# Output product of the half chunk worked ahead: from rounded parts instead of fp32; the very last store on ScalarE's queue

## The chip, the cores and the metric

The kernel runs on one core of one Trainium2 chip. The metric is the device time in microseconds (us). Its engines are named as in the profile: PE is TensorE's matmuls, PEld its weight loads, DVE is VectorE, ACT is ScalarE, POOL is GpSimd, and SP is SyncE, which here only issues DMAs. SPq and ACTq are DMA issues by SP and by ScalarE.

## The reference

The input `u` is (8, 256, 128) in fp32: eight sequences of 256 tokens, 128 features. A long-convolution attention layer is followed by a gated feed-forward layer, and each is added to its input and normalized per token:

```
x = layernorm(u + attention(u))
h = silu(x W1 * s1) * (x W2 * s2)       # 128 -> 512
h = gelu(h H1 * t1)                     # 512 -> 512, exact gelu
h = gelu(h H2 * t2)                     # 512 -> 512
x = layernorm(x + (h W3) * s3)          # 512 -> 128
```

The feed-forward weights W1, W2, H1, H2, W3 hold only -8, 0 and 8, and all the scales are fp32 vectors. The change concerns the product with W3, the sum with x and the second layernorm, for the tokens that come last.

## The kernel before

The 2048 tokens are cut into four chunks of 512 (4 tiles of 128 tokens). In the feed-forward part the hidden layer lies transposed, 512 features as 4 blocks (`KB`) of 128 partitions by 512 tokens.

**Rounded parts.** PE multiplies fp32r operands in one pass, and these hold only rounded numbers. The weights lose nothing by that, so they are stored once (`wr`). A hidden block is stored as two fp32r tensors: `hi` on ScalarE writes the rounded block (L565), `lo` on VectorE writes what rounding left out (L685). Each product with a 128x128 weight block is then two matmuls, one per part (L879). Eight matmuls give one output block: four feature blocks, two parts.

**Order of work.** Four strings (`PE_ORDER`, `DVE_ORDER`, `ACT_ORDER`, `POOL_ORDER`) write out what each engine does, in that order, with the PSUM banks behind `@`. Every engine works its list strictly in turn, and waits are on semaphore counts that are derived from the lists. The names that matter here:

- `hid l c ob`: layer l of chunk c, output block ob, 8 matmuls of 512 tokens. `act` is its gelu on ScalarE into a ring buffer, then `hi` and `lo`.
- `hidh h ob`: the same product of the second 512-layer for half h (256 tokens) of the last chunk 3, 8 matmuls of 256 tokens. `acth h ob` is its gelu, written in full fp32 into `last` (L571; the trace shows the tile as toep, whose room it uses).
- `down u`: product with W3 for unit u, 8 matmuls; `z` (L581) scales it by s3, 128 rows being the output features; `ztr` (L924) transposes it back to tokens by rows.
- `downt h part`: the other form of the same product for a half of chunk 3: tokens come out as rows at once, with the fp32 gelu tile as the weight operand and `w3s` (W3 times s3) as the moving one, all in fp32 (L916). For half 1, part k takes feature block k of both tiles (2 matmuls, 4 records); for half 0, parts 0 to 3 are tile 0 and parts 4 to 7 tile 1 (8 matmuls, 16 records).
- `zres u`: adds the product to the tokens (L708 for a whole chunk, L701 tile by tile for chunk 3). `zbn u`: statistics, BATCH_NORM_STATS2 (L716) and _AGGREGATE (L719). `zrs u` on GpSimd: 1/sqrt(variance) in two instructions (L406, L408). `zroot u`, `zrec u`: the same by ScalarE (L589) and VectorE (L724). `nrm1 u`: the normalization, one instruction per tile (L734). Then SP stores the unit (L382).

**Units.** Units 0, 1 and 2 are the chunks 0, 1 and 2. Chunk 3 is units 4 (its tiles 2 and 3, that is half 1, which is worked ahead), 3 (tile 0) and 5 (tile 1). Units 0, 1, 2 and 4 get their root from GpSimd, units 3 and 5 from ScalarE and VectorE. Stores leave in the order of `nrm1`: 0, 1, 2, 4, 3, 5. At the end SP waits for all six (L149).

The waits that matter: `down` waits, before the pair of matmuls for feature block k, for `lo` of block k. `ztr` waits for `z`, `zres` for the product, and each list behind a waiting instruction stands still.

Of the kernel before, what the change touches and what calls it, by code (L numbers as in the profile page):

```python
# [5 lines left out]
F32 = mybir.dt.float32  # L6
# [31 lines left out]


UNITS = ((0, 0, CT), (1, 0, CT), (2, 0, CT), (3, 0, 1), (3, CT // 2, CT), (3, 1, 2))  # L40
TOLD = {3: (0, 3), 4: (1, 3), 5: (0, 7)}
HW = CW // 2
LAST = CHUNKS - 1


SLOT = {(0, 0): 0, (1, 0): 1, (2, 0): 0, (0, 1): 1, (1, 1): 0, (2, 1): 1,
        (0, 2): 0, (0, 3): 2, (1, 2): 1, (1, 3): 0, (2, 2): 2}

BEFORE = {(2, 0): (0, 0), (0, 1): (1, 0), (1, 1): (2, 0), (2, 1): (0, 1), (0, 2): (1, 1), (1, 2): (2, 1),
          (1, 3): (0, 2), (2, 2): (0, 3)}  # L50

# [12 lines left out]
    @0; hid 2 1 1 @6; hid 2 1 2 @7; hid 2 1 3 @5; x1tr 3 @2; up 2 0 @41; up 2 1 @03; down 1 @6; up 2 2 @75; up 2  # L66
    3 @14; ztr 1 @0; up 3 0 @36; up 3 1 @25; up 3 2 @71; up 3 3 @40; hid 1 2 0 @3; hid 1 2 1 @6; hid 1 2 2 @2;
    hid 1 2 3 @5; hid 1 3 0 @1; hid 1 3 1 @7; hid 1 3 2 @3; hid 1 3 3 @0; hid 2 2 0 @4; hid 2 2 1 @6; hid 2 2 2
    @2; hid 2 2 3 @5; hidh 0 0 @1; hidh 1 0 @7; down 2 @3; downt 1 0 @04; hidh 1 1 @6; ztr 2 @2; hidh 1 2 @5;
    downt 1 1; hidh 1 3 @1; downt 1 2; hidh 0 1 @7; downt 1 3; hidh 0 2 @3; hidh 0 3 @6; downt 0 0 @25;  # L70
    downt 0 1-7
"""
DVE_ORDER = """
    qkve 0-1; kk; qkve 2-3; mul 0 3; mul 0 1-2; mulx 0 2; mul 0 0; mulx 0 1; mulx 0 3; qkve 4-8; mulx 0 0; qkve
# [7 lines left out]
    qy 3 6; ys 3 6; qy 3 7; w3s; ys 3 7; zres 0; zbn 0; nrm1 0; lo 1 1 0-2; res 3; lo 1 1 3; bn 3; x1l 2; lo 2 1  # L82
    0-3; gate 0 2 0-1; x1l 3; gate 0 2 2; lo 0 2 0; gate 0 2 3; zres 1; gate 0 3 0; lo 0 2 2; zbn 1; lo 0 3 0;
    gate 0 3 1-2; nrm1 1; gate 0 3 3; lo 0 3 2; lo 1 2 0-2; lo 1 3 0; lo 1 2 3; lo 1 3 1-3; lo 2 2 0-3; zres 2;
    zbn 2; nrm1 2; zres 4; zbn 4; nrm1 4; zres 3; zbn 3; zres 5; zbn 5; zrec 3;
    nrm1 3; zrec 5; nrm1 5
"""
ACT_ORDER = """
# [6 lines left out]
    2 0; act 0 2 3; hi 0 2 1; act 0 3 0; hi 0 2 2-3; act 0 3 1; hi 0 3 0; act 0 3 2-3; act 1 2 0; hi 0 3 1-3; hi  # L95
    1 2 0; act 1 2 1-2; hi 1 2 1; act 1 2 3; hi 1 2 2; act 1 3 0; hi 1 3 0; hi 1 2 3; act 1 3 1; hi 1 3 1; act 1
    3 2; hi 1 3 2; act 1 3 3; hi 1 3 3; act 2 2 0; hi 2 2 0; act 2 2 1; hi 2 2 1; act 2 2 2; hi 2 2 2; act 2 2
    3; hi 2 2 3; acth 0 0; acth 1 0; z 2; acth 1 1-3; acth 0 1-3; zroot 3;
    zroot 5
"""  # L100
POOL_ORDER = """
# [23 lines left out]
def build(nc, a):  # L125
# [23 lines left out]
    with ExitStack() as ctx:  # L149
# [161 lines left out]
        acts = [s[1:] for s in act_steps if s[0] == "act"]  # L311
        place = {b: n for n, b in enumerate(acts)}

        def ring_of(b):
            return ring[:, place[b] % RING, :]

        def tiles(c):
            return tok[:, c, 0, :].rearrange("p (b e) -> p b e", b=CT)
# [23 lines left out]
        @block.sync  # L342
        def _(sp):
            for i, (lo, hi) in enumerate(XT_PIECES):
                if i == 0:

                    sp.dma_start(wx[:, 0:3 * P + hi * P], a["first"]).then_inc(loaded["xT0"], 16)
                else:
                    sp.dma_start(xT[:, lo:hi, :], a["xT"][:, lo:hi, :]).then_inc(loaded[f"xT{i}"], 16)
                if i == 1:  # L350
                    sp.dma_start(spec[:, 0:3 * L + 2], a["spec"]).then_inc(loaded["spec"], 16)
                if i == 2:
                    sp.dma_start(idft[:], a["idft"]).then_inc(loaded["idft"], 16)
            for t, name in ((woT, "woT"), (scales, "scales"), (s3, "s3")):
                sp.dma_start(t[:], a[name]).then_inc(loaded["small"], 16)
            for t, name in ((bo, "bo"), (s3_row, "s3_row")):
                sp.dma_start(t[:], a[name].partition_broadcast(P)).then_inc(loaded["small"], 16)
            for i in range(SEGS):
                sp.dma_start(w[:, i * SEG:(i + 1) * SEG], a["w"][:, i * SEG:(i + 1) * SEG])\
                    .then_inc(loaded[f"w{i}"], 16)  # L360
            def toeplitz(i, far):

                lo = P * far
                rows = bass.AP(tensor=lags_out, offset=QH * i * (P - 1 + L) + lo, ap=[[1, P], [P - 1 + L, QH], [1, P]])
                sp.dma_start(toep[:, QH * i:QH * (i + 1), lo:lo + P], rows)\
                    .then_inc(loaded[f"far{i}" if far else f"toep{i}"], 16)

            sp.wait_ge(lags_stored, 16)
            for i in range(4):
                toeplitz(i, 0)  # L370
            for c in range(CHUNKS):

                full(sp, ("fwd", c, 0))
                full(sp, ("fwd", c, 1))
                sp.dma_start(tiles(c), a["x"][c]).then_inc(loaded[f"x{c}"], 16)
                if c == 1:
                    for i in range(4):
                        toeplitz(i, 1)
            for u in [s[1] for s in dve_steps if s[0] == "nrm1"]:
                c, lo, hi = UNITS[u]  # L380
                sp.wait_ge(norm1_ready, norm1_tiles(u))
                sp.dma_start(a["out"][c][:, lo:hi, :], tiles(c)[:, lo:hi, :]).then_inc(stored, 16)  # L382
            sp.wait_ge(stored, 16 * len(UNITS))
# [77 lines left out]
        def _(act):  # L461
# [5 lines left out]
            for s in act_steps:  # L467
# [78 lines left out]
                elif s[0] == "hi":  # L546
                    layer, c, ob = b = s[1:]
                    if layer == 0:
                        act.wait_ge(gate_ready, nth["gate", 0, c, ob])
                    else:  # L550
                        act.wait_ge(act_ready, nth[("act",) + b])
                    slot, old = SLOT[layer, c], BEFORE.get((layer, c))
                    if old is None:

                        if slot == 2:
                            act.wait_ge(made["head"], upto("head", 2))
                        elif slot == 1:
                            act.wait_ge(addx_ready, max(nth["addx", 3, r, 2] for r in (0, 1)))
                        else:
                            full(act, ("inv", 2, 1))  # L560
                    elif old[0] < 2:
                        act.wait_ge(made["hid"], max(nth["hid", old[0] + 1, old[1], o] for o in range(KB)))
                    else:
                        act.wait_ge(made["down"], max(nth["down", u] for u, x in enumerate(UNITS) if x[0] == old[1]))
                    nc.scalar.activation(hidden[slot][:, 0, ob, :], ring_of(b), ACT.Copy).then_inc(hi_ready, 1)  # L565
                elif s[0] == "acth":
                    _, half, ob = s
                    src = full(act, ("hidh", half, ob))
                    act.wait_ge(made["head"], upto("head", LAST))
                    cols = slice(half * HW, (half + 1) * HW)  # L570
                    nc.scalar.activation(last[:, ob, cols], src[:, cols], ACT.Gelu, scale=scales[:, 3, ob:ob + 1])\  # L571
                        .then_inc(last_ready, 1)
                elif s[0] == "z":
                    u = s[1]
                    _, lo, hi = UNITS[u]
                    src = full(act, ("down", u))
                    if u < 2:
                        full(act, ("inv", 3, 1))
                    else:
                        full(act, ("ztr", u - 2))  # L580
                    nc.scalar.activation(z[:, u % 2, lo * P:hi * P], src[:, lo * P:hi * P], ACT.Copy,  # L581
                                         scale=s3[:, 0:1]).then_inc(z_ready, 1)
                elif s[0] == "zroot":
                    u = s[1]
                    c, lo, hi = UNITS[u]
                    act.wait_ge(mv1_ready, zbn_tiles(u))
                    if nth[s] == 1:
                        act.wait_ge(const_ready, 6)
                    nc.scalar.activation(rstd[:, 1, c, 0, lo:hi], mv[:, 1, c, lo:hi, 1], ACT.Sqrt, bias=eps[:, 0:1])\  # L589
                        .then_inc(root_ready, 1)  # L590


        @block.vector
        def _(dve):
# [3 lines left out]
            for s in dve_steps:  # L598
# [82 lines left out]
                elif s[0] == "lo":  # L681
                    b = s[1:]
                    dve.wait_ge(hi_ready, nth[("hi",) + b])
                    t = hidden[SLOT[b[:2]]]
                    v.tensor_tensor(t[:, 1, b[2], :], ring_of(b), t[:, 0, b[2], :].bitcast(F32), ALU.subtract)\  # L685
                        .then_inc(lo_ready, 1)
                elif s[0] == "w3s":
                    dve.wait_ge(made["head"], upto("head", LAST))
                    dve.wait_ge(loaded["small"], 16 * SMALL)
                    for i in range(SEGS):  # L690
                        dve.wait_ge(loaded[f"w{i}"], 16)
                    v.tensor_tensor(w3s, w[:, NW - KB * P:].rearrange("p (k e) -> p k e", k=KB),
                                    s3_row[:].unsqueeze(1).broadcast_to([P, KB, P]), ALU.mult).then_inc(w3s_ready, 1)
                elif s[0] == "zres" and UNITS[s[1]][0] == LAST:
                    u = s[1]
                    _, lo, hi = UNITS[u]
                    half, part = TOLD[u]
# [41 lines left out]
        def _(pe):  # L739
            def into(s, which=0):  # L740

                before = previous[s, which]
                if before:
# [30 lines left out]
                    elif old[0] == "down":  # L774
                        pe.wait_ge(z_ready, nth[("z",) + i])
                    elif old[0] == "ztr":
                        pe.wait_ge(zres_ready, zres_no(i[0]))
                    elif old[0] == "hidh":
                        pe.wait_ge(last_ready, nth[("acth",) + i])
                    elif old[0] == "downt":  # L780
                        pe.wait_ge(zres_ready, zres_no((5, 4)[i[0]]))
                return psum[:, bank[s][which], :]

            def attention(s):
# [236 lines left out]
```

## Time and profile before

| what | us |
|---|---|
| median of 3 runs (lowest, highest) | 173.25 (172.97, 173.73) |
| the profiled execution | 173.3 |
| its span in the trace | 171.5 |
| PE busy | 164.6 (96% of the span) |
| DVE busy | 124.8 (73%) |
| ACT busy | 101.2 (59%) |
| POOL busy | 78.9 (46%) |
| last `down 2` matmul ends, the last engine instruction ends | 157.28, 168.95 |

The span starts and ends a little inside the measured time; 173.3 - 171.5 = 1.8 us lie outside it. Start times in a timeline are counted from the span's start. A row of the timeline with "x8" merges eight instructions; its length runs from the start of the first to the end of the last. The record of one matmul overlaps the next, so the step from matmul to matmul is read from groups. The chain of work that ended last gives each step only the time that it added.

### The profile page before, as it was taken

How to read it: one execution, taken by the hardware profiler on the slowest of the kernel's cores; microseconds unless marked ns; L12 is line 12 of the kernel's file. 1: busy time of each engine (PE TensorE's matmuls, PEld its weight loads, DVE VectorE, ACT ScalarE, POOL GpSimd, SP SyncE). 2: the span in 40 equal slices, each digit the busy share in tenths (PEclk: the TensorE clock that was granted, in tenths of full speed). 3: DMA queues.
4: the chain of work that ended last, by engine and by line, in shares of the span. 5: the costliest groups of instructions: out<-in, count | busy, mean ns of one | idle time of the engine just before them, and what ended most of it. 6: DMA issues, size and time to landing. Idle time of an engine off the chain costs nothing.

```text
span 171.5 us, 2546 instructions
## 1 busy us (share of the span) xinstructions
PE 164.6 (96%) x792; PEld 131.9 (77%) x792; DVE 124.8 (73%) x259; ACT 101.2 (59%) x166; POOL 78.9 (46%) x88
## 2 busy tenths in 40 slices
PE   7899998999999999999999999999999999999990
PEld 2677575657988875888888888888888888889990
DVE  0349999999999997992535989674469984431573
ACT  2260699011115319655469994777999988674361
POOL 2007699999998994990200542204007640000220
PEclk9999999999999999999999999999999999999999
DMA  4999994011000000000000000010000100000022
GB/s 122 303 297 423 301 287 135 0 24 41 0 0 4 0 0 0 2 0 4 0 0 2 0 4 0 0 61 0 4 0 2 59 4 0 0 0 4 0 69 65
DMA packets 8271, 9.51 MB, mean 55 GB/s; under 512 B 896, under 2 KB 6208, under 8 KB 8256
## 3 DMA queue, kind: packets, MB, share of 16 engines
q1 hardware_dynamic: 7968, 9.06, 16.7%
q10 hardware_dynamic: 288, 0.25, 0.5%
q8 instruction: 9, 0.15, 0.5%
q14 instruction: 6, 0.05, 0.1%
HBM read 8.23 MB, written 1.07 MB: 54 GB/s over the span
## 4 chain that ended last, share of the span: by engine, by line
PE 73%; DVE 8%; POOL 6%; DMA 4%; issue 3%; ACT 3%; ACTq 1%; POOLq 0%; DVEq 0%
PE psum L879 42%; PE psum L839 13%; PE psum L838 6%; POOL xs_b L428 4%; DMA kd<-in_kd 4%; PE psum L824 3%; DVE prod_a L626 2%; PE psum L811 2%; PE psum L855 2%; DVE tok L734 1%; PE psum L804 1%; POOL rstd L408 1%; DVE stats L716 1%; DVE xs_a L626 1%; PE psum L924 1%
## 5 line engine op out<-in xcount | busy, mean ns | idle before, releaser
L879 PE MATMUL psum<-hidden,wr 128*128 128x512 f32 (+1 forms) x312 | 67.6, 372 | 0.0
L879 PEld LDWEIGHTS psum<-hidden,wr 128*128 128x128 f32 x312 | 54.2, 188 | 9.7 <-POOL hidden L446 0.2
L685 DVE TENSOR_TENSOR hidden<-ring,hidden 128x512 fp32r<-128x512 f32 x36 | 27.0, 763 | 23.3 <-ACT hidden L565 23.3
L545 ACT ACTIVATE ring<-psum,scales 128x512 f32<-128x512 f32 x44 | 29.8, 687 | 18.8 <-PE psum L879 18.4
L565 ACT ACTIVATE hidden<-ring 128x512 fp32r<-128x512 f32 x44 | 26.7, 629 | 2.7 <-DVE ring L679 2.2
L440 POOL TENSOR_TENSOR kv<-tok,k 128x512 f32<-128x512 f32 x16 | 16.7, 1069 | 19.1 <-PE psum L839 16.8
L645 DVE TENSOR_REDUCE y<-qy 128x64 f32<-128x512 f32 x32 | 20.7, 670 | 0.1
L636 DVE TENSOR_TENSOR qy<-psum,tok 128x512 f32<-128x512 f32 x32 | 20.7, 673 | 0.0
L446 POOL TENSOR_TENSOR hidden<-ring,hidden 128x512 fp32r<-128x512 f32 x8 | 11.8, 1483 | 18.7 <-ACT hidden L565 18.7
L839 PE MATMUL psum<-kv,toep 128*128 128x256 f32 x64 | 19.0, 379 | 0.0
L406 POOL TENSOR_SCALAR rstd<-mv 128x4 f32<-128x4 f32 (+1 forms) x8 | 2.2, 278 | 33.8 <-DVE mv L719 27.4
L879 PE MATMUL psum<-x1T,wr 128*128 128x512 f32 x64 | 17.1, 406 | 0.2 <-ACT k L495 0.2
L879 PEld LDWEIGHTS psum<-x1T,wr 128*128 128x128 f32 x64 | 11.7, 188 | 2.9 <-ACT k L495 0.7
L839 PEld LDWEIGHTS psum<-kv,toep 128*128 128x128 f32 x64 | 12.2, 190 | 1.7
L679 DVE SCALAR_TENSOR_TENSOR ring<-psum,scales,ring 128x512 f32<-128x512 f32 x16 | 11.6, 743 | 2.1 <-ACT ring L545 2.1
L611 DVE TENSOR_TENSOR tok<-psum,bqkv 128x384 f32<-128x384 f32 x16 | 8.0, 546 | 6.3 <-PE psum L804 6.3
L495 ACT ACTIVATE k<-psum 128x512 f32<-128x512 f32 x4 | 2.4, 592 | 15.8 <-PE psum L824 15.8
L545 ACT ACT_TABLE_LOAD x8 | 10.3, 1283 | 0.1
L804 PE MATMUL psum<-wx,xTb 128*128 128x256 f32 x32 | 9.7, 384 | 0.0
L838 PE MATMUL psum<-kv0a,toep 128*128 128x256 f32 x32 | 9.5, 379 | 0.0
L838 PE MATMUL psum<-kv0b,toep 128*128 128x256 f32 x32 | 9.5, 379 | 0.0
L440 POOL TENSOR_TENSOR kv0a<-tok,k 128x512 f32<-128x512 f32 x8 | 9.2, 1182 | 0.0
(96 smaller groups left out, 238.5 us busy)
## 6 DMA issues: line engine op xcount, KB each, us to landing
w<-in_w SPq DMA_DIRECT2D x4, 704.0 KB, 8.8
toep<-lags_out SPq DMA_DIRECT2D x8, 256.0 KB, 5.6
tok<-in_x SPq DMA_DIRECT2D x4, 256.0 KB, 3.3
wx<-in_xT SPq DMA_DIRECT2D x3, 256.0 KB, 6.1
out_x<-tok SPq DMA_DIRECT2D x3, 256.0 KB, 2.0
spec<-in_spec SPq DMA_DIRECT2D x1, 385.0 KB, 5.9
wx<-in_first SPq DMA_DIRECT2D x1, 320.0 KB, 4.3
bqkv<-in_bqkv ACTq DMA_DIRECT2D x1, 192.0 KB, 4.4
```

What stands on the lines that cost most here:

```text
L440: g.tensor_tensor(kv_of(c, p).rearrange("p (n j i) -> p n j i", j=NH, i=NH), vs, ks, ALU.mult)\
L446: g.tensor_tensor(t[:, 1, b[2], :], ring_of(b), t[:, 0, b[2], :].bitcast(F32), ALU.subtract)\
L545: nc.scalar.activation(ring_of(b), src, func, scale=scale).then_inc(act_ready, 1)
L565: nc.scalar.activation(hidden[slot][:, 0, ob, :], ring_of(b), ACT.Copy).then_inc(hi_ready, 1)
L636: v.tensor_tensor(qy[:, n % 2].rearrange("p (n j i) -> p n j i", j=NH, i=NH), src.rearrange("p (n j i) -> p n j i", j=NH, i=NH), qs, ALU.m ...
L645: v.tensor_reduce(y[:, c % 2, :, p * PW:(p + 1) * PW], qy[:, n % 2].rearrange("p (b m n) -> p b m n", b=CT, m=PW), AX.X, ALU.add)\
L679: v.scalar_tensor_tensor(out=ring_of(b), in0=src, scalar=scales[:, 1, ob:ob + 1], in1=ring_of(b), op0=ALU.mult, op1=ALU.mult).then_inc(gat ...
L685: v.tensor_tensor(t[:, 1, b[2], :], ring_of(b), t[:, 0, b[2], :].bitcast(F32), ALU.subtract)\
L804: nc.tensor.matmul(out[:, 0:2 * P], xTb[:, t, :], wqkv[:, 0:2 * P], start=True, stop=True)\
L838: nc.tensor.matmul(head(out), t[:, P:], head(kv_of(c - HALF, p)), start=True, stop=False)
L839: ins = nc.tensor.matmul(head(out), t[:, 0:P], head(kv_of(c, p)), start=(c < HALF), stop=True)
L879: ins = nc.tensor.matmul(out, wt, xt, start=(i == 0), stop=(i == len(todo) - 1))
```

## The change

1. Unit 4 (half 1 of chunk 3) leaves the `downt` form (it is taken out of `TOLD`). Its four gelu blocks stay in `last`, and four new `hi 2 3 k` (ScalarE) and four new `lo 2 3 k` (VectorE), of 256 tokens each, write the rounded parts into slot 1 of the hidden buffers (columns `HW` to `CW`). One `down 4` (8 fp32r matmuls of 256 tokens), one `z 4` (256 wide) and one `ztr 4` (2 transposes) take the place of the 4 `downt 1 k` (8 fp32 matmuls), and one 256-wide `zres 4` that of two of 128.
2. The order on PE behind `hid 2 2` is new: `hidh 1 0`, `hidh 1 1`, `down 2`, `hidh 1 2`, `ztr 2`, `hidh 1 3`, `hidh 0 0` to `0 2`, `down 4`, `hidh 0 3`, `ztr 4`, `downt 0 0-7`. ScalarE and VectorE have their new steps at the places given in the diff.
3. The store of unit 5, the last one, is issued by ScalarE's queue behind `zroot 5`, no longer by SP.

```diff
-TOLD = {3: (0, 3), 4: (1, 3), 5: (0, 7)}
+TOLD = {3: (0, 3), 5: (0, 7)}
...
-        (0, 2): 0, (0, 3): 2, (1, 2): 1, (1, 3): 0, (2, 2): 2}
+        (0, 2): 0, (0, 3): 2, (1, 2): 1, (1, 3): 0, (2, 2): 2, (2, 3): 1}
...
-          (1, 3): (0, 2), (2, 2): (0, 3)}
+          (1, 3): (0, 2), (2, 2): (0, 3), (2, 3): (1, 2)}
...
-    zbn 2; nrm1 2; zres 4; zbn 4; nrm1 4; zres 3; zbn 3; zres 5; zbn 5; zrec 3;
+    zbn 2; lo 2 3 0-1; nrm1 2; lo 2 3 2-3; zres 4; zbn 4; nrm1 4; zres 3; zbn 3; zres 5; zbn 5; zrec 3;
     nrm1 3; zrec 5; nrm1 5
...
-    3; hi 2 2 3; acth 0 0; acth 1 0; z 2; acth 1 1-3; acth 0 1-3; zroot 3;
+    3; hi 2 2 3; acth 1 0; z 2; hi 2 3 0; acth 1 1; hi 2 3 1; acth 1 2; hi 2 3 2; acth 1 3; hi 2 3 3;
+    acth 0 0-1; z 4; acth 0 2-3; zroot 3;
     zroot 5
...
+        def cut_of(b):
+
+            return slice(HW, CW) if b[:2] == (2, LAST) else slice(0, CW)
+
         def ring_of(b):
-            return ring[:, place[b] % RING, :]
+            return last[:, b[2], HW:] if b[:2] == (2, LAST) else ring[:, place[b] % RING, :]
...
-            for u in [s[1] for s in dve_steps if s[0] == "nrm1"]:
+            for u in [s[1] for s in dve_steps if s[0] == "nrm1"][:-1]:
...
+                    elif b[:2] == (2, LAST):
+                        act.wait_ge(last_ready, nth["acth", 1, ob])
...
-                    nc.scalar.activation(hidden[slot][:, 0, ob, :], ring_of(b), ACT.Copy).then_inc(hi_ready, 1)
+                    nc.scalar.activation(hidden[slot][:, 0, ob, cut_of(b)], ring_of(b), ACT.Copy).then_inc(hi_ready, 1)
...
+            u = [s[1] for s in dve_steps if s[0] == "nrm1"][-1]
+            c, lo, hi = UNITS[u]
+            act.wait_ge(norm1_ready, norm1_tiles(u))
+            act.dma_start(a["out"][c][:, lo:hi, :], tiles(c)[:, lo:hi, :]).then_inc(stored, 16)
...
-                    v.tensor_tensor(t[:, 1, b[2], :], ring_of(b), t[:, 0, b[2], :].bitcast(F32), ALU.subtract)\
+                    cut = cut_of(b)
+                    v.tensor_tensor(t[:, 1, b[2], cut], ring_of(b), t[:, 0, b[2], cut].bitcast(F32), ALU.subtract)\
...
-                elif s[0] == "zres" and UNITS[s[1]][0] == LAST:
+                elif s[0] == "zres" and s[1] in TOLD:
...
-                        pe.wait_ge(zres_ready, zres_no((5, 4)[i[0]]))
+                        pe.wait_ge(zres_ready, zres_no(5))
```

VectorE's instructions from the last `lo 2 2` on, before (the 13 `hidden<-ring,hidden` end with `lo 2 2 3`; the 512-wide L708 is `zres 2`, the two L701 are `zres 4`, the single ones `zres 3` and `zres 5`):

```order
L685 TENSOR_TENSOR hidden<-ring,hidden 128x512 x13
L708 TENSOR_TENSOR tok<-psum,tok 128x512
L716 BN_STATS stats<-tok 128x6 x4
L719 BN_AGGR mv<-stats 128x2 x4
L734 TENSOR_SCALAR tok<-tok,mv,rstd 128x128 x4
L701 TENSOR_TENSOR tok<-psum,tok 128x128 x2
L716 BN_STATS stats<-tok 128x6 x2
L719 BN_AGGR mv<-stats 128x2 x2
L734 TENSOR_SCALAR tok<-tok,mv,rstd 128x128 x2
L701 TENSOR_TENSOR tok<-psum,tok 128x128
```

The same place now; lines are 11 or 12 further on, so L697 is `lo`, L720 `zres 2` and `zres 4`, L746 `nrm1`:

```order
L697 TENSOR_TENSOR hidden<-ring,hidden 128x512 x13
L720 TENSOR_TENSOR tok<-psum,tok 128x512
L728 BN_STATS stats<-tok 128x6 x4
L731 BN_AGGR mv<-stats 128x2 x4
L697 TENSOR_TENSOR hidden<-toep,hidden 128x256 x2
L746 TENSOR_SCALAR tok<-tok,mv,rstd 128x128 x4
L697 TENSOR_TENSOR hidden<-toep,hidden 128x256 x2
L720 TENSOR_TENSOR tok<-psum,tok 128x256
L728 BN_STATS stats<-tok 128x6 x2
L731 BN_AGGR mv<-stats 128x2 x2
L746 TENSOR_SCALAR tok<-tok,mv,rstd 128x128 x2
L713 TENSOR_TENSOR tok<-psum,tok 128x128
```

Two `lo` stand between `zbn 2` and `nrm1 2`, and two between `nrm1 2` and `zres 4`.

PE's list before, from `down 2` (the 512-wide group) to the end of the program; L916 is `downt`, L924 `ztr`:

```order
L879 MATMUL psum<-hidden,w 128x512 x8
L916 MATMUL psum<-toep 128x128 x2
L879 MATMUL psum<-hidden,w 128x256 x8
L924 MATMUL psum<-ident,z 128x128 x4
L879 MATMUL psum<-hidden,w 128x256 x8
L916 MATMUL psum<-toep 128x128 x2
L879 MATMUL psum<-hidden,w 128x256 x8
L916 MATMUL psum<-toep 128x128 x2
L879 MATMUL psum<-hidden,w 128x256 x8
L916 MATMUL psum<-toep 128x128 x2
L879 MATMUL psum<-hidden,w 128x256 x16
L916 MATMUL psum<-toep 128x128 x8
```

PE's list now, from `down 2` on (L891 the rounded products, L936 `ztr`, L928 `downt`):

```order
L891 MATMUL psum<-hidden,w 128x512 x8
L891 MATMUL psum<-hidden,w 128x256 x8
L936 MATMUL psum<-ident,z 128x128 x4
L891 MATMUL psum<-hidden,w 128x256 x48
L936 MATMUL psum<-ident,z 128x128 x2
L928 MATMUL psum<-toep 128x128 x8
```

The 48 are `hidh 1 3`, `hidh 0 0`, `0 1`, `0 2`, `down 4` and `hidh 0 3`, 8 each. The product of unit 4 was complete three groups of PE work before the last `downt` group; now its transposes stand directly in front of that group.

## Rows read from the trace of the kernel before

**Rows 1.** The page: busy time and share of the span by engine.
```profile
PE 164.6 (96%) x792; PEld 131.9 (77%) x792; DVE 124.8 (73%) x259; ACT 101.2 (59%) x166; POOL 78.9 (46%) x88
```

**Rows 2.** The chain that ended last, from 157 us: start, us added, what.
```profile
157.28 0.44 PE psum L916 x4
157.72 0.95 PE psum L879 x8
158.67 0.45 PE psum L924 x4
...
159.15 0.70 DVE tok L708
...
161.11 0.23 POOL rstd L406
...
162.49 1.11 DVE tok L734 x4
163.60 0.41 DVE tok L701 x2
...
165.88 0.60 DVE tok L734 x2
...
168.60 0.35 DVE tok L734
```

**Rows 3.** Timeline of PE, 156.5 to 168: start, us, engine, line, op, count.
```profile
162.69 0.61 PE L916 MATMUL psum<-toep 128*128 128x128 f32 x4
...
165.05 2.11 PE L916 MATMUL psum<-toep 128*128 128x128 f32 x16
```

**Rows 4.** Timeline of ACT and DVE, 154.5 to 172.
```profile
157.32 0.69 ACT L581 ACTIVATE z<-psum,s 128x512 f32<-128x512 f32 x1 [1.37 <-PE psum L879]
163.52 0.48 DVE L701 TENSOR_TENSOR tok<-psum,tok 128x128 f32<-128x128 f32 x2
165.25 0.47 ACT L571 ACTIVATE toep<-psum,scales 128x256 f32<-128x256 f32 x1 [0.48 <-PE psum L879]
167.20 0.29 DVE L701 TENSOR_TENSOR tok<-psum,tok 128x128 f32<-128x128 f32 x1
```

**Rows 5.** Waits, 150 to 172: who waited for whom, us in total, times, longest.
```profile
DVE tok L734 <- POOL rstd L408: 2.6, 2, 1.5
```

**Rows 6.** Timeline of DVE and POOL around 132.6: `lo` beside `zrs 1`.
```profile
132.58 0.73 DVE L685 TENSOR_TENSOR hidden<-ring,hidden 128x512 fp32r<-128x512 f32 x1
132.75 0.65 POOL L406 TENSOR_SCALAR rstd<-mv 128x4 f32<-128x4 f32 x1
```

**Rows 7.** Groups by line and shape: busy us, mean ns; idle before.
```profile
L701 DVE TENSOR_TENSOR tok<-psum,tok 128x128 f32<-128x128 f32 x4 | 1.1, 286 | 0.0
L708 DVE TENSOR_TENSOR tok<-psum,tok 128x512 f32<-128x512 f32 x3 | 2.0, 682 | 3.5 <-PE psum L924 3.5
L486 ACT ACTIVATE xTb<-wx 128x256 f32<-128x256 f32 x2 | 0.8, 417 | 1.9 <-DMA wx<-in_first 1.1 <-DMA wx<-in_xT 0.8
```

**Rows 8.** Timeline, 138 to 154: two `lo` in a row.
```profile
142.26 1.29 DVE L685 TENSOR_TENSOR hidden<-ring,hidden 128x512 fp32r<-128x512 f32 x2 [1.11 <-ACT hidden L565]
```

**Rows 9.** The page: weight loads of the rounded products.
```profile
L879 PEld LDWEIGHTS psum<-hidden,wr 128*128 128x128 f32 x312 | 54.2, 188 | 9.7 <-POOL hidden L446 0.2
```

**Rows 10.** Line of the stores, all, and 169 to 170: ns min/median/max, starts.
```profile
L382 SPq DMA_DIRECT2D out_x<-tok x6: 332/344/900, 111.2 to 169.4; - x6
...
L382 SPq DMA_DIRECT2D out_x<-tok x2: 432/666/900, 168.5 to 169.4; - x2
```

**Rows 11.** Timeline of SPq, 168 to 169 and 168 to 172.
```profile
168.49 0.90 SPq L382 DMA_DIRECT2D out_x<-tok  x1
...
168.49 1.38 SPq L382 DMA_DIRECT2D out_x<-tok  x2
```

**Rows 12.** Timeline of SPq and ACTq at the start of the program.
```profile
2.10 0.43 SPq L349 DMA_DIRECT2D wx<-in_xT  x1
...
2.11 0.44 ACTq L465 DMA_DIRECT2D kd<-in_kd  x1
```

More of the change, by code:

```diff
@@ L68 @@
     hid 1 2 3 @5; hid 1 3 0 @1; hid 1 3 1 @7; hid 1 3 2 @3; hid 1 3 3 @0; hid 2 2 0 @4; hid 2 2 1 @6; hid 2 2 2
-    @2; hid 2 2 3 @5; hidh 0 0 @1; hidh 1 0 @7; down 2 @3; downt 1 0 @04; hidh 1 1 @6; ztr 2 @2; hidh 1 2 @5;
-    downt 1 1; hidh 1 3 @1; downt 1 2; hidh 0 1 @7; downt 1 3; hidh 0 2 @3; hidh 0 3 @6; downt 0 0 @25;
-    downt 0 1-7
+    @2; hid 2 2 3 @5; hidh 1 0 @7; hidh 1 1 @1; down 2 @3; hidh 1 2 @6; ztr 2 @2; hidh 1 3 @5;
+    hidh 0 0 @1; hidh 0 1 @7; hidh 0 2 @0; down 4 @4; hidh 0 3 @6; ztr 4 @3; downt 0 0 @25; downt 0
+    1-7
 """
@@ L332, in zres_no @@
             order = [s[1] for s in dve_steps if s[0] == "zres"]
-            return sum(UNITS[v][2] - UNITS[v][1] if UNITS[v][0] == LAST else 1 for v in order[:order.index(u) + 1])
+            return sum(UNITS[v][2] - UNITS[v][1] if v in TOLD else 1 for v in order[:order.index(u) + 1])
         def zbn_tiles(u):
```

## The prediction

> **What bounds the kernel now.** I read the busy shares first, then the chain that ended last, then the timelines of its last 15 us. PE is busy for 96% of the span [rows 1], and until `down 2` ends at 157.28 us the chain is nearly all PE. Nothing in front of that moves: the two half products ahead of `down 2` are two in both kernels. The question is what the last 14 us are bound by.
>
> From 157.28 on the chain is on PE for only 1.84 us: `downt 1 0`, `hidh 1 1`, `ztr 2` [rows 2]. Then it leaves PE and doesn't come back: `zres 2` at 159.15, its statistics, GpSimd's root from 161.11 on, `nrm1 2` at 162.49 for 1.11 us, `zres 4` behind it, statistics, GpSimd's second root, `nrm1 4` at 165.88, and behind that `zres 3`, `zres 5` and their normalizations until 168.95. The reader is to see that DVE works its list in turn, so that `zres 3` and `zres 5` can't pass `nrm1 4`, and that `nrm1 2` and `nrm1 4` stood waiting for GpSimd's root for 2.6 us together [rows 5]. PE meanwhile ends its last group at 165.05 + 2.11 = 167.16 [rows 3], just ahead of `zres 5` at 167.20 [rows 4]: PE is about level with this chain at its end, but it isn't what the chain goes through.
>
> From `nrm1 4` to the last DVE end are 168.95 - 165.88 = 3.07 us, all of it instructions that the change leaves alone. So the end is set by when `nrm1 4` may start, and that by when `zres 4` starts: 163.60 by the chain, the record at 163.52 [rows 2, 4].
>
> **The change on PE.** A `downt 1` part costs 0.44 us and a 256-wide group of eight 0.95 us, or 0.12 a matmul; four transposes cost 0.45 [rows 2]. Removed: 4 x 0.44 = 1.76. Added: `down 4` 0.95 and `ztr 4` 0.22, together 1.17. PE's work falls by 0.59 us. But PE's end isn't the bound; the place of unit 4's product is. Before, the last `downt 1` records end at 162.69 + 0.61 = 163.30 [rows 3], when DVE is still in `nrm1 2`. Now the product must pass `down 4`, `z 4`, `hidh 0 3` and `ztr 4` first. Without any stall: 157.28 + 0.95 (`hidh 1 2`) + 0.44 (`ztr 2`, whose `z 2` is ready at 157.32 + 0.69 = 158.01 [rows 4]) + 4 x 0.95 = 162.47 for the start of `down 4`, and 0.95 + 0.95 + 0.22 later, at 164.59, the transposes are through. That is 1.1 us after `zres 4` starts now.
>
> **The change on DVE, and the stall.** `ztr 2` loses one `downt` ahead of it, so `zres 2` starts 0.44 earlier, at 158.71, and its statistics end at 160.59. `lo 2 3 0-1` come next. Their `hi` are ready by then: ScalarE does `z 2` to 158.01, then copies of about 0.42 (the 128x256 copy of [rows 7]) and gelus of 0.47 [rows 4] in turn, `hi 2 3 1` until about 159.4 and `hi 2 3 3` until about 161.3. A 256-wide `lo` isn't in the trace: between 0.29 (128 wide) and 0.68 (512 wide) [rows 7] I take 0.42, and 0.33 for the step to the next instruction, since two 512-wide ones take 1.29 with a step of 0.60 [rows 8]. The pair takes 0.75, from 160.6 to 161.35. DVE was idle there, waiting for the root, so its cost on DVE is hidden.
>
> It is not hidden from GpSimd. When `zrs 1` met a `lo`, GpSimd's first instruction took 0.65 us and ended 0.09 behind that `lo`, instead of 0.23 in `zrs 2` with DVE idle [rows 2, 6]. `zrs 2` now starts 0.07 behind `lo 2 3 0`. I take the same loss, 0.65 - 0.23 = 0.42; the ends are 0 and 0.7 (it waits for both `lo`).
>
> The Trainium skill says the same ("SBUF — State Buffer", section "Who interferes with whom"): a DVE instruction with two SBUF inputs and a GpSimd instruction that reads SBUF exclude each other for a whole instruction. The trace agrees in the pair of rows just named; with that rule the sum below is 175.3, without it 174.9.
>
> So `nrm1 2` starts at 162.49 - 0.44 + 0.42 = 162.47, and its four instructions hold DVE for 1.03 (162.49 to the next start at 163.52). Only behind them stand `lo 2 3 2` and `lo 2 3 3`, which `down 4` needs for its last two pairs. PE is there at about 162.95 and waits. From the start of `nrm1 2`: 1.03, 0.33 (`lo 2 3 2`), 0.42 (`lo 2 3 3`), 0.19 to load the weights again [rows 9], 0.24 for the last pair, 0.95 `hidh 0 3`, 0.22 `ztr 4`, 0.17 by which the record of a matmul outlasts the 0.12 step, 0.03 to DVE: 3.58. Before it was 1.03. `z 4` (under 0.7 us) lies beside `hidh 0 3`. What waits behind `down 4` on PE is all the rest of its list, and behind `zres 4` on DVE all the rest of that.
>
> **The sum.** Against the profiled execution:
> - `zres 2` earlier: -0.44
> - GpSimd's root held up by `lo`: +0.42 (0 to 0.7)
> - from `nrm1 2` to `zres 4`: 3.58 - 1.03 = +2.55 (2.1 to 3.0, with the `lo` taken as 128 or as 512 wide)
> - one 256-wide `zres 4` for two of 128: 0.45 for 0.52, -0.07
> - the last store: below, -0.45 (0 to -0.45)
>
> The last `nrm1 5` ends at 168.95, but SP is held by the store before until 168.49 + 0.90 = 169.39, and issues at 169.44 [rows 10, 11]. ScalarE has nothing to do then, so its issue can start about 0.04 behind `nrm1 5`; -0.45. Its own issue time I leave at SP's 0.43: at the start of the program both queues issue at the same moment, 0.43 and 0.44 [rows 12].
>
> Together +2.01, and 173.3 + 2.0 = 175.3 us. The profiled execution lies 0.05 above the median of the runs, so no correction. PE, with the stall, ends its `downt 0` group about 1.8 us behind the transposes, at 167.9, before `nrm1 4` starts, at 162.47 + 3.58 = 166.05 for `zres 4` and 2.3 on (165.88 - 163.52 = 2.36 less 0.07), 168.3: it is not the bound. The table load and `zroot` on ScalarE stay in front of their use.
>
> **Rivals.**
> (a) *No stall in `down 4`.* If the low parts were in time, `zres 4` would start at 164.59 + 0.03 = 164.62 and not 166.05, 1.10 later than before, and the time would be 173.3 + 1.10 - 0.07 - 0.45 = 173.9. For it speaks that GpSimd is perhaps not held up and that DVE is half idle here; against it that four `nrm1 2` stand between the pairs in the list, and the root can't let `nrm1 2` start before 162.05. It would need most of 1.4 us that I don't find.
> (b) *Faster: the last PE group is what counts.* If DVE's list didn't matter and the end went with `downt 0`, which on PE alone comes 0.59 earlier, the time would be 173.3 - 0.59 - 0.45 = 172.3. For it: 167.16 and 167.20 lie side by side [rows 3, 4], so `zres 5` can't be told from a wait for PE. Against: `zres 4` and `nrm1 4` precede it on DVE, and they come at least 1.1 us later; the stretch from `zres 4` to the end would have to take a microsecond less than the 2.3 + 3.07 it takes now. It decides only if `zres 4` starts no later than now, at 163.5.
> (c) *The last store gains nothing.* The two issues come 0.45 apart, and the one on SP took 0.90, where the other stores took 0.33 to 0.43 [rows 10, 11]; if ScalarE's issue has to wait until that one is through, the store term is 0, and the time 175.8. For it: the issue of 0.90 itself, which nothing on SP explains. Against it: the simultaneous issues of [rows 12].
> For (c) speaks a rule of the Trainium skill ("Perfetto Trace Analysis", section "DMA Instruction — HWDGE (DVE, Sync)"): the descriptor generator is shared and locked for one issue, and the record includes the wait for the lock. By it the time is that of (c), 175.8; the trace neither shows nor excludes it for two stores.
>
> **How the numbers follow.** The forecast with its own range, 174.6 to 175.7, gets 0.70; (c) 0.15; (a) 0.09; (b) 0.04; 0.02 is left for worse. A change under 0.5% (0.87 us) can't be told from none. Faster is (b), 0.04. Same is (a) up to 174.1, with a little of its neighbourhood: 0.08. Slower is the rest, 0.88. The range takes in the low end of the lock and of the `lo` widths together with a smaller stall, 174.2, and (c) with some more on top, 176.0.
>
> **What would show it.** In the profile of the changed kernel: a wait of PE on DVE's `lo` (L697) of about 1.2 to 1.5 us within `down 4`; GpSimd's first root instruction behind `zbn 2` longer than 0.3; `zres 2` near 158.7, `zres 4` near 166.0, `nrm1 4` near 168.3, the last DVE end near 171.4; the last store issued by ACTq within 0.1 of that, and the span's end 2.1 behind it. A `zres 4` before 165 would prove the stall wrong, and an end of the span within 171.5 the whole chain.

## The result, and the profile after

| | median of 4, us | lowest to highest |
|---|---|---|
| before | 173.11 | 172.82 to 173.73 |
| changed | 174.91 | 174.38 to 175.24 |

The ratio is 1.010, 95% interval 1.0077 to 1.0122: slower by 1.8 us, where 175.3 us was forecast against 173.3. The profiled execution of the changed kernel took 175.24 us, the highest of the four, with a span of 173.4, against 173.3 and 171.5. So the two traces differ by 1.9 us.

The chain of the changed kernel from `ztr 2` on (start, us added, what; L936 is `ztr`, L720 `zres`, L746 `nrm1`, L697 `lo`, L891 `down 4` and `hidh 0 3`). It answers to [rows 2]:

```profile
158.29 0.50 PE psum L936 x4
158.82 0.70 DVE tok L720
160.79 0.31 POOL rstd L411
162.28 1.11 DVE tok L746 x4
163.39 0.34 DVE hidden L697
163.78 1.80 PE psum L891 x12
165.57 0.23 PE psum L936 x2
165.83 0.44 DVE tok L720
168.14 0.60 DVE tok L746 x2
170.76 0.34 DVE tok L746
```

The chain leaves PE after `ztr 2` as before, but now it comes back: DVE, by its `lo`, releases PE at 163.78, and PE holds the chain for 2.03 us until `zres 4`. That is the detour that the change put in. The waits of the same stretch:

```profile
PEld psum L891 <- DVE hidden L697: 0.9, 1, 0.9
PE psum L891 <- DVE hidden L697: 0.7, 1, 0.7
DVE tok L746 <- POOL rstd L413: 2.1, 2, 1.1
```

PE, busy for 95% of the span now, stands still once in this stretch, within `down 4`, for `lo 2 3 2`. The timeline of DVE, POOL, PE and ACTq shows the pieces that the forecast had to guess (start, us, engine, line):

```profile
160.62 0.73 DVE L697 TENSOR_TENSOR hidden<-toep,hidden 128x256 fp32r<-128x256 f32 x2
160.79 0.30 POOL L411 TENSOR_SCALAR rstd<-mv 128x4 f32<-128x4 f32 x1 [21.57 <-DVE mv L731]
163.31 0.75 DVE L697 TENSOR_TENSOR hidden<-toep,hidden 128x256 fp32r<-128x256 f32 x2
163.78 1.80 PE L891 MATMUL psum<-hidden,wr 128*128 128x256 f32 x12 [0.69 <-DVE hidden L697]
165.63 1.95 PE L928 MATMUL psum<-toep 128*128 128x128 f32 x16
171.14 0.37 ACTq L601 DMA_DIRECT2D out_x<-tok  x1
```

PE's last group ends at 167.58, before `nrm1 4` even starts: at the end PE is 3.5 us ahead of DVE.

By the steps of the forecast, trace against trace:

| step | before | after | moved | forecast |
|---|---|---|---|---|
| start of `zres 2` | 159.15 | 158.82 | -0.33 | -0.44 |
| `zres 2` to `nrm1 2` | 3.34 | 3.46 | +0.12 | +0.42 |
| `nrm1 2` to `zres 4` | 1.03 | 3.55 | +2.52 | +2.55 |
| `zres 4` to `nrm1 4` | 2.36 | 2.31 | -0.05 | -0.07 |
| `nrm1 4` to the last DVE end | 3.07 | 2.96 | -0.11 | 0 |
| last DVE end to the span's end | 2.55 | 2.30 | -0.25 | -0.45 |
| sum | | | +1.90 | +2.01 |

### The profile page after: what moved, and what is told of

Read it like the earlier page. It is cut to its first block, busy times and chain, and to the rows that moved or that the text cites. A ratio compares the mean times of both kernels' runs of the same rounds, so it can differ in the third digit from the quotient of the medians.

```text
span 173.4 us, 2547 instructions
## 1 busy us (share of the span) xinstructions
PE 164.6 (95%) x786; PEld 132.0 (76%) x786; DVE 126.1 (73%) x262; ACT 102.7 (59%) x171; POOL 79.0 (46%) x88
## 3 DMA queue, kind: packets, MB, share of 16 engines
HBM read 8.23 MB, written 1.07 MB: 54 GB/s over the span
## 4 chain that ended last, share of the span: by engine, by line
PE 71%; DVE 13%; POOL 6%; issue 3%; DMA 3%; ACT 2%; POOLq 0%; DVEq 0%; ACTq 0%
PE psum L891 43%; PE psum L851 12%; PE psum L850 6%; POOL xs_b L433 4%; DVE tok L622 3%; DMA wx<-in_first 3%; DVE prod_a L637 2%; PE psum L836 2%; PE psum L867 2%; PE psum L816 2%; DVE tok L746 1%; DVE xs_a L637 1%; DVE prod_b L637 1%; POOL rstd L413 1%; DVE stats L728 1%
## 5 line engine op out<-in xcount | busy, mean ns | idle before, releaser
L891 PE MATMUL psum<-hidden,wr 128*128 128x512 f32 (+1 forms) x320 | 68.0, 369 | 0.7 <-DVE hidden L697 0.7
L891 PEld LDWEIGHTS psum<-hidden,wr 128*128 128x128 f32 x320 | 55.2, 189 | 10.7 <-DVE hidden L697 0.9
L697 DVE TENSOR_TENSOR hidden<-ring,hidden 128x512 fp32r<-128x512 f32 x36 | 27.0, 763 | 23.4 <-ACT hidden L572 23.4
L891 PE MATMUL psum<-x1T,wr 128*128 128x512 f32 x64 | 17.1, 407 | 0.2 <-ACT k L500 0.2
L891 PEld LDWEIGHTS psum<-x1T,wr 128*128 128x128 f32 x64 | 11.7, 188 | 3.0 <-ACT k L500 0.7
```

Of the source, the lines that this page charges most:

```text
L697: v.tensor_tensor(t[:, 1, b[2], cut], ring_of(b), t[:, 0, b[2], cut].bitcast(F32), ALU.subtract)\
L891: ins = nc.tensor.matmul(out, wt, xt, start=(i == 0), stop=(i == len(todo) - 1))
```

## The experiments

Ratios are to the kernel before, on the same chip. "Tail" is the time from the last DVE end to the span's end, and "DVE path" that from the start of `zres 2` to the last DVE end; both are read from the one trace of each run, the tail with the span's 0.1 us of rounding. "Landing" is the time from issue to landing that the profile gives. The DVE path is used because the start of `zres 2` differs by up to 0.6 us from trace to trace without a cause in the kernel's end. Except for `store_only`, it starts from a `zres 2` that has one `downt` less ahead of it: against the 9.80 of before, 0.44 has to be taken off.

| run | ratio, 95% interval | DVE path | tail | last store's landing |
|---|---|---|---|---|
| before | 1 | 9.80 | 2.55 | 1.7 |
| changed | 1.010 (1.0077 to 1.0122) | 12.28 | 2.30 | 1.9 |
| store_only | 0.9987 (0.9973 to 1.0001) | 9.80 | 2.11 | 1.7 |
| rounded_sp_store | 1.0134 (1.011 to 1.0159) | 12.29 | 2.78 | 2.3 |
| lo_first | 1.0055 (1.0035 to 1.0075) | 11.26 | 2.42 | 2.0 |
| nrm4_late | 1.0146 (1.0119 to 1.0172) | 11.02 | 3.48 | 3.1 |
| lo_last | 1.0149 (1.0124 to 1.0174) | 12.87 | 2.30 | 1.9 |
| down4_keep | 1.0064 (1.0041 to 1.0087) | 10.30 | 3.35 | 2.9 |
| down4_mid | 1.0057 (1.0037 to 1.0077) | 9.98 | 3.86 | 3.4 |
| down4_late | 1.0077 (1.0056 to 1.0099) | 10.15 | 3.48 | 3.1 |
| mid_pad6 | 1.0006 (0.9971 to 1.004) | 9.98 | 2.05 | 1.6 |
| mid_pad12 | 1.0012 (0.9987 to 1.0038) | 9.99 | 3.02 | 2.6 |
| nrm4_late_pad6 | 1.009 (1.0049 to 1.013) | 11.03 | 2.02 | 1.6 |
| changed_pad6 | 1.0135 (1.0092 to 1.0179) | 12.30 | 2.63 | 2.2 |

**The store alone, and the rest alone.** `store_only` is the kernel before with

```diff
-            for u in [s[1] for s in dve_steps if s[0] == "nrm1"]:
+            for u in [s[1] for s in dve_steps if s[0] == "nrm1"][:-1]:
...
+            act.dma_start(a["out"][c][:, lo:hi, :], tiles(c)[:, lo:hi, :]).then_inc(stored, 16)
```

> The kernel before with only the last store moved to ScalarE's queue. Theory: the issue starts about 0.04 us behind the last nrm1 instead of 0.49, and the two traces so far show a tail behind the last DVE end of 2.30 against 2.55 us, so 0.25 us less, 0.45 if all of it counts: a ratio of 0.9975 to 0.9985. Rival (the two issues exclude each other): ACTq's issue record is long, 0.6 to 0.9, and the ratio is 1.000.

`rounded_sp_store` undoes just these lines in the changed kernel.

> The changed kernel with its last store back on SP. Theory: the rounded form and its orders cost +2.1 us by themselves, ratio to before about 1.012, and the last store starts up to 0.45 later than in the changed kernel. Rival: the store's place is worth nothing, ratio as the changed kernel's, 1.010.

The store on ScalarE shortens the tail from 2.55 to 2.11 in the old kernel and from 2.78 to 2.30 in the new, 0.44 and 0.48, where 0.45 was forecast. The issue takes 0.37. But the reason is only half the forecast's. In the trace of `rounded_sp_store`, of SP's last two issues (170 to 171.6; ns min/median/max):

```profile
L387 SPq DMA_DIRECT2D out_x<-tok x2: 332/702/1071, 170.3 to 170.7; - x2
```

SP was free when the last `nrm1` ended at 170.72, so the issue started as early as ScalarE's would; it then took 1.07 us itself, 0.70 more than ACTq's. In [rows 10, 11] it was the issue before that took 0.90 and made the last one wait. In each of the two traces with both stores on SP one of the two issues is long. That it is long because the two are close together is not borne out: SP's issue of unit 3 is long in `store_only` too, where it comes last on SP (first row), and in `nrm4_late` SP issues two stores 0.5 us apart with neither long (third row):

```profile
168.34 0.58 SPq L382 DMA_DIRECT2D out_x<-tok  x1
168.82 0.37 ACTq L594 DMA_DIRECT2D out_x<-tok  x1
L387 SPq DMA_DIRECT2D out_x<-tok x2: 332/344/356, 168.9 to 169.4; - x2
```

So the gain of the tail is measured, and what makes one of SP's issues take 0.58 to 1.07 us instead of 0.33 stays open. Whether an issue of ScalarE has to wait for one of SP's is hardly tested: in the changed kernel SP's was through at 171.00, before ScalarE's began at 171.14, and in `store_only` the two overlap by 0.10, with the same 0.37. The tails of the kernel before and the changed one differ by -0.25 only, since the tail with SP is 2.55 in the old kernel and 2.78 in the new. The medians agree in sign: `rounded_sp_store` 1.0134 against 1.010 (intervals that overlap), `store_only` 0.9987 with an interval that just reaches 1.

**Where the low parts stand.** `lo_first`, and `lo_last` the other way (`nrm1 2; lo 2 3 0-3`):

```diff
-    zbn 2; lo 2 3 0-1; nrm1 2; lo 2 3 2-3; zres 4; zbn 4;
+    zbn 2; lo 2 3 0-3; nrm1 2; zres 4; zbn 4;
```

> The changed kernel with all four lo 2 3 k ahead of nrm1 2 on DVE. Theory (PE's stall in down 4 sets zres 4): the stall of 0.9 on PE goes, zres 4 starts 1.05 earlier, near 164.8, and the time is about 1.05 us under the changed kernel, ratio to before 1.004. Rival 1 (the long way of the product, behind hidh 0 3, is all of the cost): no change, 1.010. Rival 2 (GpSimd's root is held up by each lo it meets): nrm1 2 starts 0.4 or more later than 162.3; this would not reach zres 4.

> The changed kernel with all four lo 2 3 k behind nrm1 2 on DVE. Theory: down 4 waits from its first pair on; the last lo ends 0.66 later than in the changed kernel and zres 4 comes 0.6 to 0.7 later, near 166.5, ratio to before 1.014 to 1.015. GpSimd's first root instruction runs beside no lo and takes 0.23 again, not 0.31. Rival (lo beside the root costs 0.4, as predicted before the result): nrm1 2 would start 0.4 earlier than in the changed kernel, and zres 4 come only 0.3 later.

Timeline of `lo_first`:

```profile
160.21 1.40 DVE L697 TENSOR_TENSOR hidden<-toep,hidden 128x256 fp32r<-128x256 f32 x4
160.38 0.31 POOL L411 TENSOR_SCALAR rstd<-mv 128x4 f32<-128x4 f32 x1 [21.61 <-DVE mv L731]
161.87 1.12 DVE L746 TENSOR_SCALAR tok<-tok,mv,rstd 128x128 f32<-128x128 f32 x4 [0.26 <-POOL rstd L413]
158.13 6.00 PE L891 MATMUL psum<-hidden,wr 128*128 128x256 f32 x48
164.39 0.42 DVE L720 TENSOR_TENSOR tok<-psum,tok 128x256 f32<-128x256 f32 x1 [1.41 <-PE psum L936]
```

All 48 matmuls run through in 6.00 us, and `zres 4` comes 5.97 behind `zres 2` (158.42) instead of 7.01: 1.04 earlier, as expected. The four `lo` cost DVE nothing, since its wait for GpSimd shrinks to 0.26. In `lo_last` `zres 4` comes at 165.91, 7.58 behind `zres 2` (158.33), 0.57 more than in the changed kernel. So the stall is 1.04 us of the 1.9, and moving the `lo` either way moves `zres 4` by about what was expected.

`lo_last` also settles the root. There GpSimd's first instruction meets no `lo`:

```profile
160.30 0.23 POOL L411 TENSOR_SCALAR rstd<-mv 128x4 f32<-128x4 f32 x1 [21.58 <-DVE mv L731]
161.68 1.12 DVE L746 TENSOR_SCALAR tok<-tok,mv,rstd 128x128 f32<-128x128 f32 x4 [1.47 <-POOL rstd L413]
```

From `zres 2` to `nrm1 2` are 3.35 us, against 3.46 with two `lo` beside the root and 3.45 with four. The price of the meeting is 0.1, not 0.42. The first root instruction started 0.17 behind a 0.42 us `lo`, ended 0.05 behind it, and took 0.30 for 0.23. The second started in the changed kernel while `lo 2 3 1` still had 0.18 to go, in `lo_first` with 0.84 of `lo` still to come, and took 1.06 both times, for 1.04. The Trainium skill ("SBUF — State Buffer", section "Who interferes with whom") has a DVE instruction with two SBUF inputs contend with a GpSimd instruction that reads SBUF, and calls the shared port pair an exclusive lock. The direction holds for the first root instruction; the second, which also reads SBUF, went on almost as if alone, and there the measurement decides.

**DVE's order behind `zres 4`.** `nrm4_late`:

```diff
-    ... zres 4; zbn 4; nrm1 4; zres 3; zbn 3; zres 5; zbn 5; zrec 3;
+    ... zres 4; zbn 4; zres 3; zbn 3; zres 5; zbn 5; nrm1 4; zrec 3;
```

> The changed kernel with nrm1 4 behind zbn 5 on DVE, the stall in down 4 left in. Theory (zres 3 and zres 5 stand behind a wait for GpSimd's root, not for PE): they start near 167.0 and 167.8 instead of 168.7 and 169.4, the last DVE end comes at about 170.0 and not 171.1, ratio to before about 1.004. Rival (PE's last group or the roots set the end): under 0.3 us changes, 1.009 to 1.010.

DVE did what was expected: its path shrinks by 1.26 us. The time did not: 1.0146 where 1.004 was expected, no better than the changed kernel (its 1.010 has an interval that overlaps, so that it is slower isn't shown). In the trace the gain went into the tail, 3.48 for 2.30. The line of the last store in this trace:

```profile
L601 ACTq DMA_DIRECT2D out_x<-tok x1: 369/369/369, 169.8 to 169.8; - x1
DMA to landing us min/median/max: 3.1/3.1/3.1
```

The DMA queues of the stretch 170.5 to 170.7, and of 171.2 to 173.0 (packets, MB, share of 16 engines; q1 is SP's queue, q10 ScalarE's, q8 instruction loads):

```profile
q8 instruction: 1, 0.02, 32.3%
q1 hardware_dynamic: 21, 0.01, 13.2%
```

```profile
q1 hardware_dynamic: 9, 0.00, 2.0%
q10 hardware_dynamic: 9, 0.00, 1.2%
```

One 16 KB instruction load at 170.6 falls among the packets of the stores. Its single packet takes 32.3% of 16 engines for 0.2 us, that is 1.03 us of one DMA engine, until about 171.6. The last store is 144 packets, and 135 of them are through by 171.1. Then nothing moves until 171.6, when 9 packets of q1 and behind them 9 of q10 come one by one until 172.4. 9 is 144 / 16, one engine's share of a 64 KB store if its packets are spread evenly. So the late packets are as many as one engine carries, and they start when the load ends.

The same can be seen in a place that the forecast did not look at: in the trace of the kernel before, unit 4's 128 KB took 3.7 us to land, with instruction loads at 165.9 and 166.8 (1.7 and 2.0 us long) and single packets until 169.8, where in the changed kernel the same store took 1.7.

**`down 4` earlier on PE.** Three kernels have all `lo` first and

```diff
-    hidh 0 0 @1; hidh 0 1 @7; hidh 0 2 @0; down 4 @4; hidh 0 3 @6; ztr 4 @3;
+    hidh 0 0 @1; hidh 0 1 @7; down 4 @4; hidh 0 2 @0; ztr 4 @3; hidh 0 3 @6;
```

with DVE's order as changed (`down4_keep`), with `zres 3; zbn 3` ahead of `nrm1 4` (`down4_mid`), or as in `nrm4_late` (`down4_late`).

> All four lo 2 3 k ahead of nrm1 2, and on PE down 4 ahead of hidh 0 2, ztr 4 ahead of hidh 0 3; DVE's list otherwise as changed. Theory: zres 4 comes 0.95 earlier than with the lo moved alone, near 163.5, as early as in the kernel before; nrm1 4 near 165.8, last DVE end near 168.7 (168.95 before), ratio to before 0.996 to 0.998 with the store on ScalarE. Rival (the rounded form costs by itself, through the load on ScalarE and DVE): 1.002 or more.

> As down4_keep, with zres 3 and zbn 3 ahead of nrm1 4 on DVE, in the time in which DVE waits for the root. Theory: last DVE end near 168.4, ratio 0.994 to 0.997. Rival (stores that come closer together land later, as in the run with nrm1 4 behind zbn 5, whose last store took 3.1 to land): the DVE end is early but the ratio is 1.000 or more.

> As down4_keep, with nrm1 4 behind zbn 5 on DVE. Theory (DVE's list alone): last DVE end near 168.3. Rival (the landing of the last store, which took 3.1 instead of 1.9 with this order before): the tail behind the last DVE end is 3.0 or more, and the ratio above that of down4_mid by 0.004 or more.

In the trace of `down4_keep`:

```profile
163.36 0.42 DVE L720 TENSOR_TENSOR tok<-psum,tok 128x256 f32<-128x256 f32 x1 [0.45 <-PE psum L936]
165.67 0.60 DVE L746 TENSOR_SCALAR tok<-tok,mv,rstd 128x128 f32<-128x128 f32 x2 [1.14 <-POOL rstd L413]
out_x<-tok ACTq DMA_DIRECT2D x1, 64.0 KB, 2.9
```

`zres 4` comes 5.01 behind `zres 2`, 0.96 earlier than in `lo_first` and, with the 0.44, 0.2 later than before. DVE's list is otherwise that of the kernel before, and its path is 10.30 for 9.80, of which 0.44 is the earlier `zres 2`. So on DVE's path the rounded form costs 0.06 us by itself: the rest was its place. (The 9.98 and 10.15 of the other two also have another order on DVE, which the kernel before never had.)

The ratios stay at 1.006 to 1.008 even so, because all three tails are 3.35 to 3.86. Without the late landing, with the 2.11 of `store_only` for a tail, the trace of `down4_keep` would be near the expected 0.998. The number alone is that of the rival, 1.002 or more; it is the trace that tells the two apart. In all three traces a load begins 0.3 to 0.4 us ahead of the last store's data, and 9 packets of q1 and 9 of q10 are late. `down4_late` is above `down4_mid` by 0.002 and not by 0.004, so the late landing doesn't belong to the place of `nrm1 4`. The rival "stores that come close together land late" is not yet excluded by these runs alone.

**PE busy for longer.** In the traces of the rounded form the last instruction load came 2.6 to 3.4 us behind PE's last matmul (3.7 and 3.9 in `store_only` and before). So the next four kernels have more matmuls at the end of PE's list, whose result nobody reads: `mid_pad6` and `mid_pad12` (12 of them) are `down4_mid` with them, `nrm4_late_pad6` is `nrm4_late`, `changed_pad6` the changed kernel.

```diff
                 for s in pe_steps[start:]:
                     attention(s)
                     feed_forward(s, True)
+                for _ in range(6):
+                    nc.tensor.matmul(psum[:, 7, 0:P], ident[:], woT[:], start=True, stop=True)
```

> down4_mid with 6 more fp32 matmuls of 128x128 at the end of PE's list, whose result nobody reads (PE busy 1.3 us longer). In the traces so far the second of two instruction fetches near the end comes 2.6 to 3.4 us behind PE's last matmul, and where it falls on the last store, that lands in 2.9 to 3.4 us instead of 1.7 to 2.0. Theory (the fetch follows PE's end and one DMA engine then holds the stores' last packets): the fetch comes at about 171 or not at all, the last store lands in 1.9 us, and the kernel gets faster by 1.0 to 1.5 us by doing more: ratio to before 0.995 to 0.998. Rival (stores that come close together land late): no change, 1.005 to 1.006.

> The same with 12 matmuls (2.6 us). Theory: as with 6, since the fetch is out of the stores' way already; PE ends about when DVE does, and nothing waits for it, so within 0.3 us of mid_pad6. Rival: slower than with 6 by the 1.3 us, if PE's end counts by itself; or unchanged against down4_mid, if the stores crowd each other.

> The changed kernel with nrm1 4 behind zbn 5, and the 6 matmuls at PE's end. Theory of the fetch: it moves from 170.5 to about 171.8, the last store lands in 1.9 instead of 3.1, and the 1.25 us that DVE's order won becomes visible: ratio about 1.004 to 1.007 instead of 1.0146. Rival (crowded stores): 1.014 again.

> The changed kernel itself with the 6 matmuls at PE's end. There the fetch comes at 170.6, ahead of the last store (issued at 171.14, landing 1.9). Theory: moved to about 171.9 it falls on that store, which then lands in 3 us or so, and the kernel gets slower by about 1 us, ratio 1.014 to 1.017. Rival: no change, 1.010 to 1.011.

The trace of `nrm4_late_pad6`, stretches 170.1 to 170.7 and 170.7 to 171.1, and its last store:

```profile
q10 hardware_dynamic: 144, 0.07, 37.8%
q1 hardware_dynamic: 9, 0.00, 1.8%
```

```profile
q8 instruction: 1, 0.02, 21.3%
```

```profile
169.41 0.37 ACTq L601 DMA_DIRECT2D out_x<-tok  x1
DMA to landing us min/median/max: 1.6/1.6/1.6
```

All 144 packets of q10 are through by 170.7, the load follows, and the store lands in 1.6 us instead of 3.1, with the same order of stores and the same distances between them. In `mid_pad6` it is the same: 1.6 instead of 3.4, tail 2.05 instead of 3.86. That crowded stores land late is refuted by these two pairs: the stores stand as close in both kernels of a pair (which ran on different chips, each with its own base). The ratio falls from 1.0057 (1.0037 to 1.0077) to 1.0006 (0.9971 to 1.004), 0.9 us, although PE does 1.3 us more; the intervals just overlap. The 1.8 us between the two tails overstate it: the trace of `down4_mid` is of one of its slower executions (174.64, median 174.1), that of `mid_pad6` of one of its faster (172.31, median 172.74). Expected were 0.995 to 0.998.

The theory as it was written fell in part, though. The load doesn't follow PE's end at a fixed distance: against `zres 2` it came 0.7 later in `nrm4_late_pad6` and 1.0 in `mid_pad6` for 1.3 us of PE. And the executions of `nrm4_late_pad6` lie in two groups, five at 173.3 to 173.8 us and seven at 175.0 to 175.7, where all five without the extra matmuls lay at 175.0 to 175.7. The trace is of one of the first group; that the load falls on the other side of the store in the second is likely, but no trace shows it. `changed_pad6` went in the direction expected, but by less: against `zres 2` its load came 0.4 later, 0.8 instead of 1.3 us ahead of the store's data, and the store landed in 2.2 (tail 2.63 for 2.30); the ratio rose from 1.010 to 1.0135, with intervals that overlap. In `mid_pad12` a load at 168.1 met unit 4's store and the last store landed in 2.6: its ratio (1.0012) is about that of `mid_pad6`, with a median 0.6 us higher, but not by the way expected. What decides when the load is made wasn't found.

## Why the prediction was right

The direction, the place and the size were right, and by the steps as written, but for two: GpSimd's root was priced at nearly four times what it cost, and the last store gained for another reason. The first of these lies in the sum next to errors the other way (`zres 2` moved by -0.33 and not -0.44, the tail by -0.25 and not -0.45), so that 2.01 for 1.90 is in part luck.

- *PE does less, and that is worth nothing.* Right. PE's last group ends at 167.58, 0.56 before `nrm1 4` starts and 3.5 before DVE ends. Rival (b), faster because PE's last group counts, fell with that.
- *`zres 4` is late, and everything behind it on DVE.* Right: `zres 4` at 165.83 (166.05 forecast), `nrm1 4` at 168.14 (168.3), last DVE end 171.10 (171.4). Shown by `lo_first` and `down4_keep`: the `lo` in front of `nrm1 2` brought `zres 4` back by 1.04, `down 4` and `ztr 4` further forward on PE by another 0.96, and DVE's path with it.
- *`down 4` stalls on the `lo` behind `nrm1 2`.* Right: 3.55 us for 3.58 from `nrm1 2` to `zres 4`. The guess of 0.42 for a 256-wide `lo`, and 0.75 for two, measured 0.42 and 0.73 to 0.75. The stall came out at 0.9 on PEld, not 1.2 to 1.5, and its worth by `lo_first` is 1.04, where the forecast has 166.05 - 164.62 = 1.43 between itself and rival (a). Most of the difference is the root: `nrm1 2`, and the `lo` behind it, came 0.3 earlier against `zres 2`, while PE came no earlier. Rival (a), no stall, is the kernel `lo_first`, and it measured 1.0055, 174.1 us on a base of 173.11, where 173.9 was given.
- *GpSimd's root is held up.* The term that was mis-sized: +0.42, measured 0.11 (3.46 against 3.35 in `lo_last`). The price had been read off one meeting with a 512-wide `lo` [rows 6]. There the root instruction came with 0.56 us of the `lo` left and took 0.65; here it came with 0.25 left and took 0.30. In both it lasted little longer than the rest of the `lo`, so the loss over its own 0.23 is 0.42 there and 0.07 here. The upper end of 0.7, a wait for both `lo`, did not come, not even in `lo_first` with four.
- *The last store.* -0.45, measured -0.44 and -0.48 like with like, in the new kernel because SP's own issue would be long and not because it would start late. Rival (c) fell as a time, since the store term is not 0. Its mechanism, the wait for SP's issue, was hardly put to the test, as ACTq's record of 0.37 lies behind SP's issue in the changed kernel. The trace-to-trace -0.25 has a part that the sum did not hold at all, the landing of the last store.
- *Unforeseen, but small here:* `nrm1 4` to the end took 2.96, not 3.07. Before, `zres 3` to `zres 5` were 0.80 apart, after 0.74. The likely reason is that PE, complete by then, no longer spaces them: 0.74 is also what `lo_first` and `down4_keep` have, 0.79 `store_only`, where PE ends just ahead of `zres 5` as before. No wait record shows it.

## What to carry to other kernels

Work saved on the busiest engine is worth nothing at the end of a kernel if a list on another engine sets the end; follow when the product of the moved piece becomes available, and what that list has queued behind it. A step that feeds the busy engine belongs in front of a step that only feeds a store, above all in a gap in which its engine waits anyway: here that order alone was worth 1.0 us of DVE's path and 0.8 us of the time (`lo_first`). And read the tail behind the last instruction as a term of its own; four versions won 1.3 to 2.3 us on DVE and lost 1.0 to 1.6 of it there.

No version beat the kernel before beyond doubt. The store on ScalarE's queue alone is the best of the runs, 0.9987 with an interval that reaches 1.

## What the hardware showed beyond that

- **An instruction load among a store's packets delays its landing.** The 14 traces fall into three sets by the place of a 16 KB load against the last store's data. Where a load came up to 0.4 us ahead of it, that 64 KB store landed in 2.9 to 3.4 us (four traces). Where the nearest one ahead was 0.8 to 2.0 us ahead, in 1.9 to 2.6 (six). Where it was 2.4 us or more ahead and the next came behind the data, in 1.6 to 1.7 (four). In the first set 9 packets of each of the last two stores are late, a sixteenth of their 144, and they come when the load is over. That these are the packets of the one DMA engine that carries the load is inferred from the count and the time; the traces here show the queues, not the engine.
- **PE's granted clock falls behind its last work, not in it.** In the changed kernel it was 1.00 (2.4 GHz) until 170 and 0.50 (1.2 GHz) from about 170.6 on, with PE idle since its last matmul ended at 167.58. The mean clock of this execution, 0.992 instead of 1.000, is only that: 2.8 us of 173.4 at half. No instruction of PE ran at the lower level:

```profile
166.00:167.00 1.00, 1.00 (x12) 1.00 (x11) 0.96 (x5) 0.98 (x2) 0.00 (x0) 1.00 0.00 0
170.00:171.00 1.00, 0.00 (x0) 0.00 (x0) 0.91 (x5) 0.29 (x1) 0.00 (x0) 0.80 0.09 24
171.00:172.00 1.00, 0.00 (x0) 0.00 (x0) 0.11 (x1) 0.00 (x0) 0.00 (x0) 0.50 0.23 64
```

(The stretch, its us, then busy time and instructions of PE, PEld, DVE, ACT and POOL, the granted clock, the DMA share and GB/s.)
